# First block reordered, with output statistics by batch and the next block's first batch inside it; projections with one bank of norms and their transposes put first

## What was changed

In the first attention the ternary weights are formed between the copies of the Gram matrices, and the softmax weights one batch earlier; GpSimd adds batch 2 to x only after VectorE has normalised batch 0 for the feed-forward part. Batch 3 of the attention is finished after the second chunk's squares. The output statistics are taken by batch, the first two after the chunks 3 and 5, with fewer small operations, and the last two chunks' outputs are read from PSUM. VectorE adds all batches to x. Statistics, normalisation and transposes of batch 0 of the second block move into the first block. In the projections ScalarE normalises the other batches, the transposes stand ahead of the value products, and the norms of a batch's four groups lie in one PSUM bank that is read directly, with two banks in turn.

```diff
+            def rms(b):
+                tb = slice(b * TB, (b + 1) * TB)
+                act.wait_ge(q_read, 2 * b + 2)
+                nc.scalar.activation(q1[:, tb], ssq[:, tb], ACT.Sqrt, scale=1.0 / FF).then_inc(rms_done, 1)
+
+            def deviations(b):
+                tb = slice(b * TB, (b + 1) * TB)
+                act.wait_ge(s_done, b + 1)
+                nc.scalar.activation(q2[:, tb], f_v128[:, tb], ACT.Sqrt, scale=1.0 / D).then_inc(rms_done, 1)
+
+            def output_normed(b):
+                act.wait_ge(scale_done, b + 1)
+                for t in range(b * TB, (b + 1) * TB):
+                    u = nc.scalar.activation(f_Z[:, t, :], f_O[:, t, :], ACT.Identity, bias=f_nmr[:, t:t + 1],
+                                             scale=q1[:, t:t + 1])
+                u.then_inc(u_done, 1)
+
+            def last_normed():
+                act.wait_ge(scale_done, B)
+                for j in range(4):
+                    t = T - TB + j
+                    u = nc.scalar.activation(f_Z[:, t, :], pD[0][:, j * P:(j + 1) * P], ACT.Identity,
+                                             bias=f_nmr[:, t:t + 1], scale=q1[:, t:t + 1])
+                u.then_inc(u_done, 1)
...
+            def next_normed(k):
+                act.wait_ge(n_scale, 1)
+                for t in range(4 * k, 4 * k + 4):
+                    z = nc.scalar.activation(R["Z"][:, t, :], X[:, t, :], ACT.Identity, bias=n_nmr[:, t:t + 1],
+                                             scale=n_r1[:, t:t + 1])
+                z.then_inc(n_z, 1)
...
+            def f_normed(b):
+                act.wait_ge(factors_done, 1)
+                for t in range(b * TB, (b + 1) * TB):
+                    z = nc.scalar.activation(f_Z[:, t, :], X[:, t, :], ACT.Identity, bias=f_nmr[:, t:t + 1],
+                                             scale=f_r1[:, t:t + 1])
+                z.then_inc(f_z2_done, 1)
...
             std(0)
+            normed(0)
             std(1)
-            normed(0)
+            normed(1)
             std(2)
-            normed(1)
             f_std(0)
             normed(2)
             f_zt(0)
-            std(3)
             f_std(1)
             for k in range(NCH):
-                if k == 2:
-                    f_std(2)
-                    f_std(3)
-                if k + 1 < NCH:
+                if k + 1 < NCH and k != 1:
                     f_zt(k + 1)
-                if k == NCH - 1:
...
-            act.wait_ge(scale_done, 1)
-            for t in range(2 * TB):
-                u = nc.scalar.activation(f_Z[:, t, :], f_O[:, t, :], ACT.Identity, bias=f_nmr[:, t:t + 1],
-                                         scale=q1[:, t:t + 1])
-                if t % TB == TB - 1:
-                    u.then_inc(u_done, 1)
-            deviations(1, PARTS[1])
+                if k == 1:
+                    std(3)
+                    f_std(2)
+                    f_zt(2)
+                if k == 2:
+                    f_normed(2)
+                if k in (3, 5):
+                    rms(k // 2 - 1)
+                    deviations(k // 2 - 1)
+                if k == 3:
+                    f_std(3)
+                if k in (4, 6):
+                    output_normed(k // 2 - 2)
+            rms(2)
+            act.wait_ge(n_var, 1)
+            nc.scalar.activation(n_r1[:], n_v128[:], ACT.Sqrt, bias=R["c_eps"], scale=1.0 / D).then_inc(n_std, 1)
+            deviations(2)
+            next_normed(0)
+            output_normed(2)
+            rms(3)
+            deviations(3)
+            last_normed()
+            next_normed(1)
+            for k in range(2):
+                act.wait_ge(n_mm1, k + 1)
+                nc.scalar.copy(R["ZT"][:, k * CH:(k + 1) * CH], f_pT[k][:]).then_inc(f_zt_done, 1)
 
...
+                if b == 2:
+                    pool.wait_ge(f_z_done, 1)
                 nc.gpsimd.tensor_tensor(X[:, tb, :], X[:, tb, :], Y[:, tb, :], ALU.add).then_inc(ps, 1)
...
-            for k in range(NCH):
+            for k in range(NCH - 1):
                 pool.wait_ge(sq_done, FC * (k + 1))
+                if k in (3, 5):
+                    pool.wait_ge(s_done, k // 2)
...
-            pool.wait_ge(u2_done, 1)
-            nc.gpsimd.tensor_tensor(X[:, 2 * TB:3 * TB, :], X[:, 2 * TB:3 * TB, :], f_Z[:, 2 * TB:3 * TB, :], ALU.add
-                                    ).then_inc(f_ps, 1)
-            for b in range(2):
-                tb = slice(b * TB, (b + 1) * TB)
-                pool.wait_ge(u_done, b + 1)
-                nc.gpsimd.tensor_tensor(X[:, tb, :], X[:, tb, :], f_Z[:, tb, :], ALU.add).then_inc(f_ps, 1)
-            pool.wait_ge(f_ps, NCH + 3)
...
+            def f_factors(b):
 
                 tb = slice(b * TB, (b + 1) * TB)
                 v.wait_ge(f_std_done, b + 1)
-                c.run(nc.vector.reciprocal(f_r1[:, tb], f_r1[:, tb]))
-                c.run(nc.vector.tensor_tensor(f_r2[:, tb], f_r2[:, tb], f_r1[:, tb], ALU.mult))
-                c.run(nc.vector.tensor_scalar(f_r2[:, tb], f_r2[:, tb], 1e-8, None, ALU.add))
-                c.run(nc.vector.reciprocal(f_r2[:, tb], f_r2[:, tb]))
-                c.run(nc.vector.tensor_tensor(f_r1[:, tb], f_r2[:, tb], f_r1[:, tb], ALU.mult))
+                c.run(nc.vector.scalar_tensor_tensor(f_r2[:, tb], f_r1[:, tb], 1e-8, f_r2[:, tb], ALU.mult, ALU.add))
+                c.run(nc.vector.reciprocal(f_r1[:, tb], f_r2[:, tb]))
+                if b == 2:
+                    nc.vector.scalar_tensor_tensor(f_nmr[:, tb], f_mean[:, tb], -1.0, f_r1[:, tb], ALU.mult,
+                                                   ALU.mult).then_inc(factors_done, 1)
+
+            def f_normed(b):
                 for t in range(b * TB, (b + 1) * TB):
                     z = nc.vector.tensor_scalar(f_Z[:, t, :], X[:, t, :], f_mean[:, t:t + 1], f_r1[:, t:t + 1],
                                                 ALU.subtract, ALU.mult)
-                    if t % TB == TB - 1:
-                        z.then_inc(f_z_done, 1)
+                z.then_inc(f_z_done, 1)
...
+            def last_outputs(k):
+                v.wait_ge(down_mm, k + 1)
+                for j in range(4):
+                    c.mark(nc.vector.bn_stats(f_st[:, 4 * k + j, :], pD[k % 2][:, j * P:(j + 1) * P]))
+                v.wait_ge(sum_mm, k + 1)
+                nc.vector.tensor_copy(ssq[:, 4 * k:4 * k + 4], pQ[k % 2][:, 0:4]).then_inc(q_read, 1)
+
+            def f_variances(b):
+                tb = slice(b * TB, (b + 1) * TB)
                 c.wait()
-                v.wait_ge(q_read, (NCH - 2, NCH)[part])
-                finish_stats(nc, c, f_st[:, ts], mean2[:, ts], f_v128[:, ts], f_t1[:, ts], f_t2[:, ts]).then_inc(s_done, 1)
-                v.wait_ge(rms_done, 2 * part + 1)
-                c.run(nc.vector.tensor_scalar(q1[:, ts], q1[:, ts], 1e-8, None, ALU.add))
...
+            def rms_added(b):
+                tb = slice(b * TB, (b + 1) * TB)
+                v.wait_ge(rms_done, 2 * b + 1)
+                c.run(nc.vector.tensor_scalar(q1[:, tb], q1[:, tb], 1e-8, None, ALU.add))
+                c.run(nc.vector.tensor_tensor(f_t1[:, tb], q1[:, tb], q1[:, tb], ALU.mult))
+                nc.vector.scalar_tensor_tensor(f_v128[:, tb], f_t1[:, tb], EPS * D, f_v128[:, tb], ALU.mult,
+                                               ALU.add).then_inc(s_done, 1)
+
+            def f_scales(b):
+                tb = slice(b * TB, (b + 1) * TB)
+                v.wait_ge(rms_done, 2 * b + 2)
+                c.run(nc.vector.reciprocal(q1[:, tb], q2[:, tb]))
+                nc.vector.scalar_tensor_tensor(f_nmr[:, tb], mean2[:, tb], -1.0, q1[:, tb], ALU.mult,
                                                ALU.mult).then_inc(scale_done, 1)
...
+            def last_normed():
+                for j in range(4):
+                    t = T - 4 + j
+                    u = nc.vector.tensor_scalar(f_Z[:, t, :], pD[1][:, j * P:(j + 1) * P], mean2[:, t:t + 1],
+                                                q1[:, t:t + 1], ALU.subtract, ALU.mult)
+                c.run(u)
+
+            def added(b):
+                tb = slice(b * TB, (b + 1) * TB)
+                v.wait_ge(u_done, b + 1)
+                c.run(nc.vector.tensor_tensor(X[:, tb, :], X[:, tb, :], f_Z[:, tb, :], ALU.add))
+
+            def square_sums(k):
+                v.wait_ge(sq_done, FC * (k + 1))
+                c.run(nc.vector.tensor_tensor(SQ[:, k % 3, 0:2, :], SQ[:, k % 3, 0:2, :], SQ[:, k % 3, 2:4, :], ALU.add))
+                nc.vector.tensor_tensor(SQ[:, k % 3, 0, :], SQ[:, k % 3, 0, :], SQ[:, k % 3, 1, :], ALU.add
+                                        ).then_inc(last_sqs, 1)
+
+            def next_stats():
+                stats_of(nc, c, X[:, 0:TB, :], n_st, TB)
+                finish_stats(nc, c, n_st[:], n_mean[:], n_v128[:], n_t1[:], n_t2[:]).then_inc(n_var, 1)
+
+            def next_scales():
+                v.wait_ge(n_std, 1)
```

(288 more changed lines are left out.)

58 lines of the change are left out of this document (16 added, 42 removed).

## The program it belongs to

```
def _layernorm over the last axis: (x - mean) / sqrt(var + 1e-5)
x = x + _layernorm(_L0_attn_ref(_layernorm(x), ...))
x = x + _layernorm(_L0_ffn_ref(_layernorm(x), w_up, w_down))
x = x + _layernorm(_L1_attn_ref(_layernorm(x), ...))    # 16 heads of 8; q, k rotated
x = x + _layernorm(_L1_ffn_ref(_layernorm(x), ...))     # 24 experts, top 2

def _ternary_linear(x, w):              # _L0_ffn_ref: gelu between two of these, 128 -> 512 -> 128
    alpha = jnp.mean(jnp.abs(w))
    w_q = jnp.sign(w) * (jnp.abs(w) > 0.5 * alpha)
    rms = jnp.sqrt(jnp.sum(x * x, axis=-1, keepdims=True)) / jnp.sqrt(d)
    return jnp.einsum('bsd,fd->bsf', x / (rms + 1e-8), w_q)
```

## Baseline

| | us |
| --- | --- |
| Median of 3 executions | 1117.26 |
| Lowest and highest of them | 1112.72 and 1119.31 |
| The profiled execution | 1115.23 |
| Its span on the core | 1113.4 |
| TensorE busy in the span | 896.5 (81%) |
| ScalarE busy | 761.4 (68%) |
| VectorE busy | 603.1 (54%) |
| GpSimd busy | 350.1 (31%) |

### Its profile

One profiled execution on the slowest core, in us unless ns is written; L12 is line 12 of the kernel. 1 busy time (PEld: TensorE's weight loads), 2 busy tenths in 40 slices (PEclk: granted clock), 3 DMA queues, 4 the chain that ended last, 5 costly groups with the idle time before them and its releaser, 6 DMA issues. The chain is left out here.

```text
span 1113.4 us, 19273 instructions
## 1 busy us (share of the span) xinstructions
PE 896.5 (81%) x6642; PEld 419.9 (38%) x6642; DVE 603.1 (54%) x2008; ACT 761.4 (68%) x1092; POOL 350.1 (31%) x332
## 2 busy tenths in 40 slices
PE   2866983775699999999989999998988988786650
PEld 2653653332122222222222222332355667355650
DVE  7379857887201545454443416252561346488877
ACT  1234342356799999999999999998575684655520
POOL 5412523455300000000000000030677667774553
PEclk9676986888799999999999999999988999888885
DMA  5000000246344412111121211136797775666451
GB/s 170 1 1 0 1 1 0 59 113 171 87 150 147 117 44 62 44 57 45 30 57 44 64 43 49 38 92 171 223 204 153 180 238 147 215 206 181 142 138 54
DMA packets 92539, 109.68 MB, mean 99 GB/s; under 512 B 12125, under 2 KB 66014, under 8 KB 92330
## 3 DMA queue, kind: packets, MB, share of 16 engines
q1 hardware_dynamic: 78932, 78.80, 23.4%
q0 software_dynamic: 11264, 27.80, 10.7%
q10 hardware_dynamic: 2262, 2.06, 0.6%
HBM read 68.90 MB, written 39.71 MB: 98 GB/s over the span
## 5 line engine op out<-in xcount | busy, mean ns | idle before, releaser
L1517 ACT ACTIVATE s_e<-s_ps 128x1024 f32<-128x1024 f32 x512 | 476.7, 1069 | 12.2 <-PE s_ps L1687 11.3
L1700 PE MATMUL s_acc<-s_e,s_v 128*32 128x512 f32 x2048 | 274.1, 608 | 0.7 <-ACT s_e L1517 0.7
L1135 POOL DMA_INDIRECT x_in<-x_tokens,rows_of x72 | 72.1, 1001 | 459.5 <-DVE rows_of L1291 424.1
L1687 PE MATMUL s_ps<-qk 51*128 51x512 bf16 x1024 | 180.2, 387 | 23.4 <-ACT s_e L1517 10.2
L1687 PEld LDWEIGHTS s_ps<-qk 51*128 51x128 bf16 x1024 | 41.3, 93 | 273.0 <-ACT s_e L1517 254.4
L2036 PE MATMUL e_py<-w,qk 128*96 128x128 f32 x768 | 102.9, 282 | 0.0
L2036 PEld LDWEIGHTS e_py<-w,qk 128*96 128x96 f32 x768 | 92.6, 170 | 0.0
L2006 PE MATMUL e_ph<-w,qk 128*32 128x512 f32 x576 | 80.3, 632 | 6.2 <-ACT e_hs L2099 6.2
L2131 ACT ACTIVATE qk<-e_pn,ln_hid 128x384 f32<-128x384 f32 x96 | 63.0, 664 | 31.4 <-PE e_pn L2020 31.4
L1135 POOL DMA_INDIRECT e_ya<-y_rows,take x64 | 66.3, 1036 | 30.8 <-issue 26.6
L1700 PEld LDWEIGHTS s_acc<-s_e,s_v 128*32 128x32 f32 x2048 | 40.4, 108 | 80.3 <-issue 52.9
(11 more groups left out here) (429 smaller groups left out, 1448.9 us busy)
## 6 DMA issues: line engine op xcount, KB each, us to landing
h_rows<-e_hs SPq DMA_DIRECT2D x54, 256.0 KB, 4.4
w<-in_w SPq DMA_DIRECT2D x10, 768.0 KB, 5.7
qk<-parts_q SPq DMA_DIRECT2D x60, 96.0 KB
qk<-parts_k SPq DMA_DIRECT2D x60, 96.0 KB
h_rows<-x_res SPq DMA_DIRECT2D x16, 256.0 KB, 4.2
qk<-parts_k SPq DMA_DIRECT2D x60, 64.0 KB
parts_q<-b_parts SPq DMA_DIRECT2D x16, 192.0 KB, 2.7
parts_k<-b_parts SPq DMA_DIRECT2D x16, 192.0 KB, 2.7
```

What stands on the lines that cost most here:

```text
L1135: nc.gpsimd.indirect_dma_start(dst, None, rows, bass.IndirectOffsetOnAxis(ap=idx, axis=0), compute_op=op).then_inc(R["landed"][k % FLIGHT] ...
L1517: nc.scalar.activation(E[g % 4][:, 2 * pair:2 * pair + 2, :], pS[BUFFER["score", 2 * g + pair]][:].rearrange("p (a s) -> p a s", a=2), ACT ...
L1687: last = nc.tensor.matmul(pS[BUFFER["score", 2 * g + pair]][:, a * CH:(a + 1) * CH], K[c % 2][rows, pair, j * P:(j + 1) * P], Q[c % 2][row ...
L1700: last = nc.tensor.matmul(acc[hu % 2][32 * h:32 * h + 32, :], V4[c % 2][:, j, h, :], E[g % 4][:, h, :], start=j == 0, stop=j == TB - 1)
```

## Expected

It took the first 285 us or so to be set by chains between engines, none full throughout; its terms summed to about 32 us saved, predicting 1086 us, between 1073 and 1103 us, with chance 0.92 of over 0.5% faster.

## On the chip

Run time went down by 2.4%.

The changed kernel took 1088.72 us (median of 4 executions, 1087.41 to 1094.43), the kernel before 1115.72 us beside it (4 executions): ratio 0.9757, 95% interval 0.9728 to 0.9785, so 27.0 us less.

The account below looks back on a forecast made before the run.

Parts of the forecast that it names:

- The sum of the prediction: Savings up to the attention: 2.6 + 4 + 4.3 + 5 + 6 + 2 + 8, about 32 us.
- the term for the low clock: Products behind TensorE's wait, end of first block: at full clock the last product down takes about half; 5 us off.
- nearly all of it would reach the end: Attention begins only when the projections are done, so what the first 285 us or so saves reaches the end nearly whole.
- 6.6 us were forecast: First block: ternary weights leave the chain, 2.6 us; batch 0 normalised without GpSimd and with fewer small operations, 4 us.
- the expected 4 us: Normalising batch 0 in the first block took 4.28 us, twice what was expected without GpSimd's add; 4 us off.
- 4.3 and 5 us were forecast: Ahead of the last Gelu TensorE's 4.28 us wait goes; products behind it at full clock give another 5 us.
- the other outcome that was named: Chunk statistics stop Gelu, clock falls two or three times, ScalarE's normalisation paces projections: about 1125 us; slower had chance 0.03.
- 6 us were forecast for the next block's first batch: Block boundary: batch 0's statistics, normalisation, transposes and copies, 185.44 to 192.62 us on the chain; about 6 us goes.
- 2 us for a shorter tail of the last batch: End of first block: the last batch's shorter tail gives about 2 us.
- 8 us were forecast by VectorE's load: Projections: VectorE, busy 17.41 of 20 us, loses perhaps 3 us a batch, some given back; 8 us over four batches.

## Review

### Why the prediction was right

It said 1086 us, and 1088.7 us was measured. The main cause of the gain is the new first block: put in alone it made the kernel 16.4 us faster. In its trace, 5.1 us came ahead of the first product up, 6.3 us in the chunks and 5.0 us in the tail behind the last product down. The new projections, put in alone, gave 9.1 us; together that is 25.5 of the 27.0 us. The sum of the prediction came close in part by luck: the term for the low clock was twice too large, the tail and the projections paid more than was forecast, and 6.3 us of what was gained were lost again behind. Point by point:

- That the stretch up to the attention would be about 32 us shorter was right: 33.4 us in the traces. That nearly all of it would reach the end was wrong: 6.3 us did not. The attention's Exps took 487.4 to 488.3 us in three kernels with the old projections and 489.9 to 490.4 us in five with the new ones. What follows took 339.7 to 341.6 and 341.5 to 345.0 us, ranges that touch, so that part may be the spread of the executions.
- The ternary weights out of the chain, batch 0 normalised without GpSimd beside it, and fewer small operations: 6.6 us were forecast, and the first product up comes 6.7 us earlier (91.5 us in the mean of three kernels with the old order, 84.8 us in five with the new). The parts were not right. 4.8 us are gained already at the first product with the softmax weights. TensorE's wait ahead of it, 3.58 us in all three kernels with the old order, is gone in all five with the new, in which the ternary weights are out of the way and the softmax weights are ready a batch earlier. The other 1.2 us lie within the spread of the five kernels, in which this product started at 46.8 to 50.2 us. At batch 0 the expected 4 us came (from its first factor to its last normalised tile 6.8 us before, 2.6 us after), but GpSimd's adds took back about 3, since two VectorE operations of 8 columns ahead of it now take 1.7 us each beside them instead of 0.17. Under 2 us of the gain lie between the two products.
  The Trainium skill, "SBUF — State Buffer", section "Who interferes with whom", says that only the port pair shared by VectorE and GpSimd makes two engines contend, and that it is an exclusive lock. The trace agrees: the small operation started at 65.43 us ended at 67.14 us, when GpSimd's add (64.76 us, 2.35 us long) ended. In the kernel before, one such operation was held for 1.61 us too.
  The first product with the softmax weights, before:

```profile
53.70 0.80 PE L573 MATMUL a_pm<-a_pj,a_w 128*128 128x128 f32 x2 [3.58 <-DVE a_w L475]
```

  And after:

```profile
47.15 0.80 PE L677 MATMUL a_pm<-a_pj,a_w 128*128 128x128 f32 x2
```

- The wait ahead of the last Gelu and the low clock behind it: 4.3 and 5 us were forecast, and the chunks are 6.3 us shorter. The mechanism was right, and moving only those statistics behind the last Gelu took 6.8 us from the chunks. But the 5 us, which were to come from the last product down running in half its 7.93 us at full clock and from the products up, were a misreading: the line of 7.93 us holds the products down of two chunks and not of one, and most of them already ran at clock 1.00. At clock 1.00 throughout the same 64 products took 7.31 us, not half, and the four products up ahead of them 1.8 us instead of 3.6, so the low clock had cost 2.4 us. The statistics by batch put waits of their own into the chunks, of 3.06, 1.19 and 1.19 us, so that TensorE's waits for Gelu there fell only from 7.7 to 6.1 us; but the clock did not fall behind them. So the other outcome that was named, Gelu stopped by these statistics and the clock low two or three times (about 1125 us), did not come. What was gained in the chunks is mostly clock: TensorE's busy time there fell by 3.7 us, and the clock was 0.90 in the mean before and 0.98 after; part of this lies in the first 10.4 us, which ran at 0.66 before and 0.84 after. Moving the statistics alone gave no time to the kernel (1114.7 us against 1116.2), as the tail grew by 3.9 us; in the whole change the tail is shorter as well.
- The boundary and the tail: 6 us were forecast for the next block's first batch, prepared inside the first block, and 2 us for a shorter tail of the last batch; 8.7 us came, in other parts. Preparing the next batch inside the first block is worth 2.8 us in the traces and nothing that the times show (1088.7 us with it, 1089.0 us without), since it delays the last batch by 1.7 us on ScalarE. The shorter tail is worth more than was forecast: 19.5 us fell to 14.5 us without the next batch, with no adds on GpSimd and the last tiles read from PSUM by two engines; the shares of the two were not measured.
- The projections: 8 us were forecast by VectorE's load, and 10.2 us came. The load was read from one busy window, 17.41 of 20 us; over the whole stretch it was 70.7 of 93.6 us. Giving the normalisation of three batches back to VectorE lengthened the projections from 83.5 to 88.0 us; putting the transposes back to their old place did not (81.0 us). What gave the rest of the 10.2 us was not tested. The traces show two stretches in which VectorE does not set the pace; that they kept the projections from gaining more is likely, but no run removed them. The SyncE queue's issues come last: the last VectorE operation ends at 245.1 us, the queue issues until 250.5 us, and the attention's first instructions run at 250.9 us (282.2, 283.9 and 284.3 us before). And TensorE waits 7.27 us, where before it was 2.39, while ScalarE waits for the stores of the first unit to land and issues its loads (8.16 us, before 7.47). Two lines of the kernel after show them:

```profile
221.42 2.07 PE L1080 MATMUL b_pa<-b_zt,b_wab 128*128 128x512 f32 x2 [7.27 <-ACT b_zt L895]
...
248.37 2.12 SPq L876 DMA_DIRECT2D shifts<-b_sh  x4
```

### What to carry to other kernels

Read a stage's gain in the stage that it hands to as well: statistics moved out of the pipeline gave 6.8 us there and took 3.9 us in the tail, and a batch prepared early saved 4.5 us and cost 1.7 us in front of it. Before a line of a timeline is priced at another clock, look at how many instructions it holds and at which clock they ran: 64 products down took 7.93 us with the clock low at their start and 7.31 us without. Where one engine was busy three quarters of a stretch, 7.1 us of its work were worth 4.5 us; look then for what ends the stretch behind it, here the queue that issues the stores. GpSimd's adds are worth moving to a place where VectorE runs nothing short that others wait for, or to VectorE itself, as in the new tail; what that move gives alone was not measured.

### What was not expected of the hardware

TensorE's clock was granted differently to the same instructions: in five kernels with the same code up to there it was 0.50 to 0.74 at 40 to 45 us, and the first product with the softmax weights came at 46.8 to 50.2 us. In the attention, TensorE waits once for the normalised output in both kernels. The timeline before:

```profile
584.45 0.39 PE L1687 MATMUL s_ps<-qk 51*128 51x512 bf16 x2 [2.75 <-DVE l_o L1614]
584.96 1.02 ACT L1517 ACTIVATE s_e<-s_ps 128x1024 f32<-128x1024 f32 x1 [2.20 <-PE s_ps L1687]
```

And after:

```profile
551.62 0.61 PE L1806 MATMUL s_ps<-qk 51*128 51x512 bf16 x2 [2.76 <-DVE l_o L1733]
552.35 1.02 ACT L1636 ACTIVATE s_e<-s_ps 128x1024 f32<-128x1024 f32 x1 [2.42 <-PE s_ps L1806]
...
554.67 1.94 ACT L1636 ACTIVATE s_e<-s_ps 128x1024 f32<-128x1024 f32 x2 [1.30 <-PE s_ps L1806]
```

The wait is the same, 2.75 and 2.76 us. Behind it the clock stayed at 1.00 in the kernel before, while after the change it fell to 0.50 for about 7 us, and ScalarE was busy 22.40 us of the 25 us that begin 300 us after the first Exp, against 24.62 us before. So 2.2 us of what was given back were lost there; the five kernels with the new projections all show it (22.4 to 22.5 us), in the two others with the old ones it also fell, for a shorter time (23.95 and 23.72 us). What makes the clock fall behind the one wait and not behind the other stays open.
